# Relative-position attention on Trainium2: full-row matmuls, and weights by distance by skewed reads and TensorE transposes

## The chip, the cores and the metric

The kernel runs on all 8 cores of one Trainium2 chip; each core computes one sequence of the batch, with its own copy of the program. The time is device microseconds of the slowest core, lower is better. The profile is of one execution, on its slowest core (core 1).

## What is computed

A pre-norm transformer layer on x of 8 x 2048 x 1024, float32: attention with learned relative positions, then a mixture of 8 experts with one expert for each token. Cut to what matters here:

```python
qkv = layernorm(x) @ w_attn                 # 16 heads of 64
rel = tril(t[:, None] - t[None, :])         # the distance, t = 0..2047
att = (q @ k.T) / 8 + einsum('btd,tsd->bts', q, embk[rel])
att = softmax(where(causal, att, -inf))
y   = att @ v + einsum('bts,tsd->btd', att, embv[rel])
x   = x + y @ w_proj
x   = x + gate * expert(layernorm(x))       # top 1 of 8, relu, 1024 -> 2048 -> 1024
```

The tables embk and embv have 1024 rows and a distance past their end takes the last row. So the kernel subtracts that row from the tables, adds it to v, and handles only the nearest 1024 distances by table.

## The kernel before

Each core has three stages: the qkv projection, attention with the output projection, and routing with the experts. Everything is written with explicit semaphores; each engine runs its own program in order.

**Attention** goes through 256 steps. Step v is one head of one tile of 128 queries: tile i = v // 16, head h = v % 16. A tile i has i + 1 blocks of 128 keys and min(i + 1, 8) blocks of distances. `attention_order()` writes out one list of work items by hand, and every engine's program walks that same list and does its own part of each item, so the list is the order on each engine. Its items, with the lines of the profile:

- `r`: q times the table of distances, up to 512 columns at a time (TensorE L904, from `ekr_sb`), ten steps ahead; ScalarE copies the result to `prv_sb` (L601).
- `rw`, `rd`: for a pair of heads, SyncE writes that to a table `rs` in memory (L494) and reads it back skewed, each row one element further (L504), so that `rel_sb` is by key.
- `qk`: q times k (L909), in chunks of 512 keys; VectorE adds `rel_sb` and keeps the row's extreme (L732). In both kinds of matmul head h takes the 64 rows of its parity in `q_sb`, `k_sb` and `ekr_sb`.
- `exp`: ScalarE's exponential into `p_sb`, four steps deep (L612).
- `t`, `av`: groups of up to 8 blocks of `p_sb` are transposed by TensorE into one of two PSUM banks (L865), copied to one of three slots of `pt_sb` by VectorE or, each third group, by ScalarE (L651), and multiplied with v one group later (L925).
- `pw`, `bt`, `yrel`: the weights by distance. SyncE writes the pair's weights skewed into a table `bm` (L513), reads them back with two transposing DMAs into `bt_sb` (L522), and TensorE multiplies them with `evr_sb`, eight steps behind (L933), into the same PSUM sums.
- `ys`, `xl`, `yt`, `proj`, `nsc`, `norm`, `xst`, `xt`, `lg`: once a tile, scaling, output projection (L948), residual, norm and router logits. `xl` loads x for the residual into one of two buffers.

A wait on SyncE holds every later DMA of that list. POOL loads the first expert's w1 behind the last `qk` (L1059), and its w2 when all `av` are done (L1063).

Of the kernel before, what the change touches and what calls it, by code (L numbers as in the profile page):

```python
# [16 lines left out]
T = 2048  # L17
# [13 lines left out]
Y_LAG = 8  # L31
NB = 15
# [47 lines left out]

def attention_order():
# [4 lines left out]
    pending = None  # L86
    for n in range(NV + Y_LAG + 20):
        keys = range(len(chunks((n // 16 + 1) * 128)) if n < NV else 0)
        ahead = range(len(chunks(distances((n + R_AHEAD) // 16))) if n + R_AHEAD < NV else 0)
        groups = range((n - 2) // 128 + 1 if 0 <= n - 2 < NV else 0)  # L90
        for c in range(4):
            if c in keys:
                order.append(("qk", n, c))
            if c in ahead:
                order.append(("r", n + R_AHEAD, c))
            if c == 0 and 0 <= n - 1 < NV:
                order.append(("exp", n - 1, 0))
            if c in groups:
                order.append(("t", (n - 2, c), 0))
                if pending:  # L100
                    order.append(("av", pending, 0))
                pending = (n - 2, c)
        if n == NV + 2:
            order.append(("av", pending, 0))
        w = n - Y_LAG
        if 0 <= w < NV:
            order.append(("yrel", w, 0))
            if w % 8 == 7:
                order.append(("ys", w // 16, w % 16 // 8))
# [27 lines left out]
def build():  # L137
# [57 lines left out]
    with ExitStack() as gctx:  # L195
# [7 lines left out]
        onesm_sb = E(nc.sbuf_tensor("onesm_sb", [128, 128], BF16))  # L203
# [5 lines left out]
        ekr_sb = E(nc.sbuf_tensor("ekr_sb", [128, ND], BF16))  # L209
        evf_sb = E(nc.sbuf_tensor("evf_sb", [128, 64], F32))  # L210
# [6 lines left out]
        xt_sb = E(nc.sbuf_tensor("xt_sb", [128, 2 * C], F32))  # L217
# [21 lines left out]
        s_tab = sem("s_tab")  # L239
        s_exp = sem("s_exp")  # L240
# [3 lines left out]
        s_yr = sem("s_yr")  # L244
# [29 lines left out]
        with ExitStack() as actx:  # L274
# [20 lines left out]
            bt_sb = A(nc.sbuf_tensor("bt_sb", [128, 6 * ND], BF16))  # L295
# [8 lines left out]
        with ExitStack() as fctx:  # L304
# [12 lines left out]
            oh_sb = A(nc.sbuf_tensor("oh_sb", [128, 128], BF16))  # L317
            r16_sb = A(nc.sbuf_tensor("r16_sb", [128, 5 * 16], F32))
# [4 lines left out]
            widx_sb = A(nc.sbuf_tensor("widx_sb", [128, NB], U32))  # L323

# [7 lines left out]
        def xt(i):  # L332
            return xt_sb[:, (i % 2) * C:(i % 2 + 1) * C]
# [12 lines left out]
        def qT(v):  # L346
            i, h = divmod(v, 16)
            return q_sb[64 * (h % 2):64 * (h % 2) + 64, i * XW + h // 2 * 128:i * XW + (h // 2 + 1) * 128]

        def kT(v, a, b):  # L350
            h = v % 16
            return k_sb[64 * (h % 2):64 * (h % 2) + 64, h // 2 * T + a:h // 2 * T + b]
# [15 lines left out]
        def bt(v):  # L368
            o = v % 6 * ND
            return bt_sb[:, o:o + ND]  # L370
# [94 lines left out]
        def sync_prog(sp):  # L465
# [15 lines left out]
            for kind, u, b in stage2:  # L481
# [25 lines left out]
                elif kind == "pw":  # L507
# [3 lines left out]
                    if u >= NSLOT:  # L511
                        sp.wait_ge(s_bt[(u - NSLOT) % 3], count(u - NSLOT, 3, 32))
# [685 lines left out]
```

## Time and profile before

| | us |
|---|---|
| median of 3 runs | 2196.49 |
| runs | 2184.93, 2196.49, 2198.93 |
| span of the profiled execution, slowest core | 2192.9 |
| that execution's own time | not given apart from the three runs |
| spans of the eight cores | 2110.6 to 2192.9 |
| TensorE busy | 1700.7 (78%) |
| ScalarE busy | 826.3 (38%) |
| VectorE busy | 746.2 (34%) |
| POOL busy | 239.8 (11%) |

The rows of the section below are read so: PE is TensorE's matmuls, PEld its weight loads, DVE is VectorE, ACT ScalarE, SPq the queue of SyncE that issues DMAs. A window's clock is the mean of the clock that TensorE was granted in it, 1.00 for 2.4 GHz and 0.50 for 1.2 GHz. The DMA share is the summed time of the packets over 16 engines; packets overlap, so it can pass 1. In a timeline, the bracket at a row's end is the idle time before it and what ended it. Since matmuls are pipelined, the start of one to the start of the next says more than a row's own duration.

### The profile page before, as it was taken

How to read it: one execution, taken by the hardware profiler on the slowest of the kernel's cores; microseconds unless marked ns; L12 is line 12 of the kernel's file. 1: busy time of each engine (PE TensorE's matmuls, PEld its weight loads, DVE VectorE, ACT ScalarE, POOL GpSimd, SP SyncE). 2: the span in 40 equal slices, each digit the busy share in tenths (PEclk: the TensorE clock that was granted, in tenths of full speed). 3: DMA queues.
4: the chain of work that ended last, by engine and by line, in shares of the span. 5: the costliest groups of instructions: out<-in, count | busy, mean ns of one | idle time of the engine just before them, and what ended most of it. 6: DMA issues, size and time to landing. Idle time of an engine off the chain costs nothing.

```text
span 2192.9 us, 36813 instructions; the slowest of 8 cores (2110.6 to 2192.9 us)
## 1 busy us (share of the span) xinstructions
PE 1700.7 (78%) x11533; PEld 933.1 (43%) x11533; DVE 746.2 (34%) x1913; ACT 826.3 (38%) x1506; POOL 239.8 (11%) x266
## 2 busy tenths in 40 slices
PE   1999467899988999989898889812098709888897
PEld 0444123444444444445454445511065406555553
DVE  3221233454554555555555655612000100000011
ACT  1332245566664555555554645410022102121210
POOL 5000000000000000000000000003123403333331
PEclk9999555555565555555555655665599959989998
DMA  9217457999999999988687776593969999268630
GB/s 183 68 55 246 81 131 175 215 230 235 266 253 248 229 218 228 197 181 205 177 178 177 187 177 167 143 177 114 181 100 177 186 181 200 67 97 143 106 71 22
DMA packets 406875, 365.72 MB, mean 167 GB/s; under 512 B 282559, under 2 KB 323663, under 8 KB 398498
## 3 DMA queue, kind: packets, MB, share of 16 engines
q1 hardware_dynamic: 373682, 265.60, 52.4%
q0 software_dynamic: 33008, 97.77, 23.5%
q8 instruction: 102, 1.67, 0.4%
q14 instruction: 83, 0.68, 0.1%
HBM read 358.84 MB, written 151.79 MB: 233 GB/s over the span
## 4 chain that ended last, share of the span: by engine, by line
PE 64%; issue 8%; DMA 7%; another core or an unknown queue 6%; SPq 6%; ACT 4%; DVE 4%; POOL 1%; DVEq 0%; ACTq 0%; POOLq 0%
PE ps_s L1011 11%; PE ps_s L909 9%; PE ps_t L865 9%; PE ps_s L889 5%; PE ps_s L904 5%; PE ps_y L989 5%; PE ps_t L989 5%; SPq L522 5%; PE ps_y L925 4%; PE ps_s L948 4%; PE ps_y L933 3%; PE ps_s L884 3%; DMA bm<-p_sb 2%; DVE s_sb L732 2%
## 5 line engine op out<-in xcount | busy, mean ns | idle before, releaser
L601 ACT CAST prv_sb<-ps_s 128x512 bf16<-128x512 f32 (+3 forms) x448 | 240.1, 540 | 436.3 <-PE ps_s L904 378.1
L1011 PE MATMUL ps_s<-xb_sb,w_sb 128*128 128x256 bf16 x1920 | 248.7, 291 | 195.1 <-DMA xb_sb<-xs 140.9
L909 PE MATMUL ps_s<-k_sb,q_sb 64*128 64x512 bf16 (+3 forms) x640 | 314.6, 510 | 31.6 <-DVE mx_sb L732 30.1
L612 ACT ACTIVATE p_sb<-s_sb,mx_sb 128x128 bf16<-128x128 f32 (+15 forms) x256 | 308.3, 1204 | 74.4 <-DMA bm<-p_sb 40.9
L865 PEld LDWEIGHTS ps_t<-eye_sb,p_sb 128*128 128x128 bf16 x2176 | 191.0, 131 | 312.7 <-issue 312.7
L732 DVE CUSTOM_DVE_ANT_0 s_sb<-ps_s,rel_sb,mx_sb 128x512 f32<-128x512 f32 (+3 forms) x384 | 249.5, 650 | 206.3 <-PE ps_s L909 186.3
L865 PE MATMUL ps_t<-eye_sb,p_sb 128*128 128x128 bf16 x2176 | 282.6, 295 | 46.6 <-ACT p_sb L612 45.2
L640 ACT ACTIVATE hT_sb<-ps_s,b_sb 128x256 bf16<-128x256 f32 x240 | 99.0, 472 | 547.2 <-PE ps_s L1011 430.2
L1011 PEld LDWEIGHTS ps_s<-xb_sb,w_sb 128*128 128x128 bf16 x1920 | 196.3, 104 | 246.7 <-issue 213.8
L904 PE MATMUL ps_s<-ekr_sb,q_sb 64*128 64x512 bf16 (+3 forms) x448 | 245.0, 548 | 17.3 <-ACT prv_sb L601 16.2
L925 PE MATMUL ps_y<-v_sb,pt_sb 128*128 128x64 bf16 x2176 | 182.5, 236 | 52.1 <-ACT pt_sb L651 38.5
L732 DVE CUSTOM_DVE_ANT_0 s_sb<-ps_s,rel_sb 128x512 f32<-128x512 f32 (+3 forms) x256 | 163.6, 639 | 160.9 <-ACT p_sb L612 74.7
L845 DVE SCALAR_TENSOR_TENSOR xg_sb<-ps_t,meta_sb,xg_sb 128x512 f32<-128x512 f32 x30 | 22.5, 751 | 535.5 <-PE ps_t L991 493.6
L925 PEld LDWEIGHTS ps_y<-v_sb,pt_sb 128*128 128x128 bf16 x2176 | 153.6, 130 | 63.8 <-issue 62.9
L651 DVE COPY pt_sb<-ps_t 128x1024 bf16<-128x1024 bf16 (+7 forms) x256 | 136.7, 534 | 89.0 <-PE ps_t L865 61.7
L933 PE MATMUL ps_y<-evr_sb,bt_sb 128*128 128x64 bf16 x1600 | 125.0, 234 | 51.4 <-DMA bt_sb<-bm 51.3
L933 PEld LDWEIGHTS ps_y<-evr_sb,bt_sb 128*128 128x128 bf16 x1600 | 88.9, 122 | 142.0 <-issue 138.6
L1059 POOL DMA_DIRECT2D w_sb<-w x4 | 2.1, 544 | 1196.3 <-PE ps_s L909 1196.3
L889 PE MATMUL ps_s<-xnT,wqkv_sb 128*128 128x512 bf16 x512 | 114.3, 383 | 7.7 <-ACT xnT L582 7.7
L989 PE MATMUL ps_y<-w_sb,hT_sb 128*128 128x512 bf16 x480 | 108.8, 380 | 0.0
L989 PE MATMUL ps_t<-w_sb,hT_sb 128*128 128x512 bf16 x480 | 108.7, 379 | 0.0
L948 PE MATMUL ps_s<-wproj_sb,yT_sb 128*128 128x512 bf16 x256 | 88.1, 521 | 25.9 <-ACT yT_sb L620 25.9
(123 smaller groups left out, 1220.8 us busy)
## 6 DMA issues: line engine op xcount, KB each, us to landing
rs<-prv_sb SPq DMA_DIRECT2D x72, 512.0 KB, 3.5
rel_sb<-rs SPq DMA_DIRECT2D x64, 576.0 KB, 5.1
bm<-p_sb SPq DMA_DIRECT2D x64, 576.0 KB, 5.4
xt_sb<-x SPq DMA_DIRECT2D x32, 512.0 KB, 4.9
x_spill<-xt_sb SPq DMA_DIRECT2D x16, 512.0 KB, 4.8
w_sb<-w POOLq DMA_DIRECT2D x8, 1024.0 KB, 29.4
xs<-fill_sb SPq DMA_DIRECT2D x30, 260.0 KB, 4.8
wqkv_sb<-w_attn POOLq DMA_DIRECT2D x24, 256.0 KB, 22.1
```

The costliest lines, as they stand in the source:

```text
L601: act.copy(prv(u, a, e), ps_s[k][:, 0:e - a]).then_inc(s_free[k], 1)
L612: act.activation(pw(u, 0, n), s_sb[:, u % 2 * T:u % 2 * T + n], AF.Exp, bias=neg_max(u, last), scale=-1.0, accum_out=sums(u)).then_inc(s_e ...
L732: dve.tensor_tensor_reduce(s_sb[:, u % 2 * T + a:u % 2 * T + e], ps_s[k][:, 0:e - a], bias, -1.0, 3.0e38 if b == 0 else neg_max(u, b - 1), ...
L865: ins = pe.transpose(ps_t[k][:, cb * 128:(cb + 1) * 128], src[:, cb * 128:(cb + 1) * 128], eye_sb[:])
L889: ins = pe.matmul(ps_s[k][:], wqkv_sb[:, wcol:wcol + 128], xnT[:, xcol:xcol + 512], start=(kk == 0), stop=(kk == 7))
L904: pe.matmul(ps_s[k][:, 0:e - a], qT(u), ekr_sb[half:half + 64, ND - nd + a:ND - nd + e], start=True, stop=True).then_inc(s_full[k], 1)
L909: pe.matmul(ps_s[k][:, 0:e - a], qT(u), kT(u, a, e), start=True, stop=True).then_inc(s_full[k], 1)
L925: ins = pe.matmul(ps_y[h // 8][:, (h % 8) * 64:(h % 8 + 1) * 64], pt_sb[:, o + j * 128:o + (j + 1) * 128], v_sb[:, col:col + 64], start=(o ...
L933: ins = pe.matmul(ps_y[h // 8][:, (h % 8) * 64:(h % 8 + 1) * 64], bt(u)[:, j * 128:(j + 1) * 128], evr_sb[:, (8 - nt + j) * 64:(9 - nt + j ...
L948: ins = pe.matmul(ps_s[k][:], yT_sb[:, kk * 128:(kk + 1) * 128], wproj_sb[:, kk * C + dc * 512:kk * C + (dc + 1) * 512], start=(kk == 0), ...
L989: pe.matmul(ps_o[2 * half + dc], hT(n, m)[:, half * 128:(half + 1) * 128], w2(q, m, m + 1)[:, dc * 512:(dc + 1) * 512], start=(m == 0), st ...
L1011: ins = pe.matmul(ps_s[m // 2 % 4][:, m % 2 * 256:m % 2 * 256 + 256], w1(q, kk, kk + 1)[:, m * 128:(m + 1) * 128], xb(n)[:, kk * 256:(kk + ...
```

## The change

**Rows.** `ekr_sb` becomes twice as wide: its first half has the table in rows 0 to 63 and zeros below, the second half the reverse, so that `r` takes all 128 rows of a head pair of `q_sb` and picks the head by the half of the table. For `qk`, POOL copies each half-tile of 8 heads into `qz_sb`, whose other rows are zero; k is taken with all 128 rows of the pair.

**Weights by distance.** `pw` writes the weights plainly; `bt` reads a pair with one skewed DMA into `pd_sb`, by distance. TensorE transposes them as a further group of the step, number 2 (`FAR`), eight steps behind; the group goes through the same PSUM banks, copies and `pt_sb` slots as the others, and is multiplied with `evr_sb`. `yrel` is gone.

**Order.** A product follows two groups behind its transposes, not one. Of four copies ScalarE makes one. x has one buffer in attention instead of two; some small buffers move, and `onesm_sb` is set later.

The core of the diff:

```diff
+P_LAG = 2
+FAR = 2
+def products(key):
+    v, g = key
+    out = [("av", key, 0)]
+    if g == FAR and v % 8 == 7:
+        out.append(("ys", v // 16, v % 16 // 8))
+    return out
 def attention_order():
...
-        groups = range((n - 2) // 128 + 1 if 0 <= n - 2 < NV else 0)
+        groups = [(n - 2, g) for g in range((n - 2) // 128 + 1 if 0 <= n - 2 < NV else 0)]
+        if 0 <= n - Y_LAG < NV:
+            groups.append((n - Y_LAG, FAR))
...
+            if c < len(groups):
+                order.append(("t", groups[c], 0))
+                made.append(groups[c])
+                if len(made) > P_LAG:
+                    order += products(made.pop(0))
...
+        def q_alone(v):
+            o = (v // 8 % 2) * C + v % 8 * 128
+            return qz_sb[:, o:o + 128]
...
+        def by_scalar(key):
+            return grp_no[key] % 4 == 3
...
                 elif kind == "pw":
...
-                    sp.dma_start(out=AP(bm.tensor, slot + WR - 1 - nn, dram_skew),
+                    sp.dma_start(out=AP(bm.tensor, slot + 128, [[WR, 128], [128 * WR, 2], [1, nn]]),
...
                 elif kind == "bt":
...
-                        sp.wait_ge(s_yr, 2 * u - 4)
-                    for hh in range(2):
...
-                                     in_=bm[row:row + 128, 128 + ND - nd:128 + ND], transpose=True
+                        tbank_ready(sp, ("t", (2 * u - 5, FAR)))
+                    sp.dma_start(out=AP(pd_sb[:].tensor, (u % 3) * 2 * ND, [[6 * ND, 128], [ND, 2], [1, nd]]),
+                                 in_=AP(bm.tensor, slot + 129 + i * 128 - lo - nd, [[WR + 1, 128], [128 * WR, 2], [1, nd]])
...
                 elif kind == "xl":
-                    if i >= 2:
-                        sp.wait_ge(s_spill[i % 2], 16 * (i // 2))
-                        sp.wait_ge(s_xn2, i - 1)
+                    if i >= 1:
+                        sp.wait_ge(s_spill[(i - 1) % 2], 16 * ((i - 1) // 2 + 1))
+                        sp.wait_ge(s_xn2, i)
...
-            dve.memset(onesm_sb[:], 1.0).then_inc(s_ms, 1)
+            dve.memset(ekr_sb[:], 0.0).then_inc(s_ms, 1)
-            dve.memset(gap_sb[:], 0.0).then_inc(s_ms, 1)
+            dve.memset(qz_sb[:], 0.0).then_inc(s_ms, 1)
...
                 elif kind == "r":
-                    pe.matmul(ps_s[k][:, 0:e - a], qT(u), ekr_sb[half:half + 64, ND - nd + a:ND - nd + e],
+                    pe.matmul(ps_s[k][:, 0:e - a], q_pair(u), ekr_sb[:, o + a:o + e],
...
                 elif kind == "qk":
-                    pe.matmul(ps_s[k][:, 0:e - a], qT(u), kT(u, a, e), start=True, stop=True).then_inc(s_full[k], 1)
+                    if u % 8 == 0 and b == 0:
+                        pe.wait_ge(s_qz, 2 * (u // 8 + 1))
+                    pe.matmul(ps_s[k][:, 0:e - a], q_alone(u), k_pair(u, a, e), start=True, stop=True).then_inc(s_full[k], 1)
                 elif kind == "t":
+                    if g == FAR:
+                        pe.wait_ge(s_bt[v // 2 % 3], count(v // 2, 3))
+                        transposes(("t", u), pd(v), blocks(u))
...
+            for g in range(NV // 8):
+                i = g // 2
+                if g >= 2:
+                    v = 8 * (g - 1) - 1
+                    bank_ready(gp, ("qk", v, len(key_chunks(v)) - 1))
+                for half in range(2):
+                    gp.tensor_copy(qz_sb[...], q_sb[...]).then_inc(s_qz, 1)
```

On TensorE, one step of tile 8 before (buffers are numbered):

```order
L909 MATMUL ps_s0<-k_sb,q_sb 128x512
L904 MATMUL ps_s2<-ekr_sb,q_sb 128x512
L865 MATMUL ps_t0<-eye_sb,p_sb 128x128 x8
L925 MATMUL ps_y0<-v_sb,pt_sb 128x64
L909 MATMUL ps_s1<-k_sb,q_sb 128x512
L904 MATMUL ps_s3<-ekr_sb,q_sb 128x512
L865 MATMUL ps_t1<-eye_sb,p_sb 128x128
L925 MATMUL ps_y0<-v_sb,pt_sb 128x64 x8
L909 MATMUL ps_s0<-k_sb,q_sb 128x128
L933 MATMUL ps_y0<-evr_sb,bt_sb 128x64 x8
```

and one step of that tile now:

```order
L940 MATMUL ps_s0<-k_sb,qz_sb 128x512
L933 MATMUL ps_s2<-ekr_sb,q_sb 128x512
L894 MATMUL ps_t0<-eye_sb,p_sb 128x128 x8
L966 MATMUL ps_y1<-v_sb,pt_sb 128x64
L940 MATMUL ps_s1<-k_sb,qz_sb 128x512
L933 MATMUL ps_s3<-ekr_sb,q_sb 128x512
L894 MATMUL ps_t1<-eye_sb,p_sb 128x128
L966 MATMUL ps_y0<-evr_sb,pt_sb 128x64 x8
L940 MATMUL ps_s0<-k_sb,qz_sb 128x128
L894 MATMUL ps_t0<-eye_sb,pd_sb 128x128 x8
```

The products with `evr_sb` now read `pt_sb`, and a group of eight transposes of `pd_sb` stands ahead of each step's end; each product follows two groups of transposes behind its own.

On VectorE, one step of tile 9 before in which ScalarE has no copy; L732 is the score reduction and L651 the copy:

```order
L732 ISA s_sb,mx_sb<-ps_s1,rel_sb 128x512
L732 ISA mx_sb 128x1
L651 COPY pt_sb<-ps_t0 128x1024
L732 ISA s_sb,mx_sb<-ps_s0,rel_sb,mx_sb 128x512
L732 ISA mx_sb 128x1
L651 COPY pt_sb<-ps_t1 128x256
L732 ISA s_sb,mx_sb<-ps_s1,rel_sb,mx_sb 128x256
L732 ISA mx_sb 128x1
```

and such a step now, where these are L760 and L675:

```order
L760 ISA s_sb,mx_sb<-ps_s0,rel_sb 128x512
L760 ISA mx_sb 128x1
L675 COPY pt_sb<-ps_t1 128x1024
L760 ISA s_sb,mx_sb<-ps_s1,rel_sb,mx_sb 128x512
L760 ISA mx_sb 128x1
L675 COPY pt_sb<-ps_t0 128x256
L760 ISA s_sb,mx_sb<-ps_s0,rel_sb,mx_sb 128x256
L760 ISA mx_sb 128x1
L675 COPY pt_sb<-ps_t1 128x1024
```

Three copies stand where there were two, the third of them of the transposed weights by distance.

On SyncE, the DMAs of a pair of heads in the late tiles before, from one `rs` write to the next:

```order
L494 DMA rs<-prv_sb 128x2x1024
L504 DMA rel_sb<-rs 128x2x1152
L513 DMA bm<-p_sb 128x2x1152
L522 DMA_TRANSPOSE bt_sb<-bm 128x8x128 x2
L494 DMA rs<-prv_sb 128x2x1024
```

and now:

```order
L521 DMA rs<-prv_sb 128x2x1024
L531 DMA rel_sb<-rs 128x2x1152
L540 DMA bm<-p_sb 128x2x1152
L547 DMA pd_sb<-bm 128x2x1024
L521 DMA rs<-prv_sb 128x2x1024
```

The two transposing reads became one plain read of both heads.

## Rows read from the trace of the kernel before

**Rows 1.** Windows: us, busy PE, PEld, DVE, ACT, POOL, clock, DMA share, GB/s.

```profile
245.00:299.00 54.00, 25.11 (x141) 12.80 (x141) 14.57 (x72) 23.19 (x87) 0.00 (x0) 0.50 0.40 87
299.00:497.00 198.00, 161.21 (x1090) 80.87 (x1090) 89.40 (x267) 111.19 (x266) 0.00 (x0) 0.57 0.89 201
497.00:878.00 381.00, 346.64 (x2522) 180.00 (x2523) 197.50 (x539) 222.58 (x380) 0.00 (x0) 0.56 1.03 238
878.00:1391.00 513.00, 458.80 (x3445) 250.13 (x3443) 294.52 (x758) 277.45 (x385) 0.00 (x0) 0.57 0.77 183
1391.00:1437.00 46.00, 38.96 (x400) 25.52 (x400) 28.08 (x67) 22.02 (x24) 2.12 (x4) 0.70 0.60 121
1437.00:1589.00 152.00, 11.60 (x94) 6.82 (x91) 12.95 (x39) 3.10 (x5) 30.02 (x32) 0.52 0.79 157
```

**Rows 2.** Windows of both clocks, in the same columns.

```profile
600.00:624.00 24.00, 24.00 (x171) 12.13 (x170) 12.83 (x31) 16.64 (x29) 0.00 (x0) 0.50 1.13 253
636.00:649.00 13.00, 11.45 (x152) 6.84 (x152) 10.01 (x26) 11.44 (x21) 0.00 (x0) 1.00 1.10 255
1202.00:1211.00 9.00, 8.21 (x69) 4.88 (x68) 4.74 (x13) 4.60 (x7) 0.00 (x0) 0.50 0.94 226
1203.00:1204.00 1.00, 1.00 (x9) 0.29 (x7) 0.12 (x1) 0.00 (x0) 0.00 (x0) 0.50 1.04 406
1212.00:1217.00 5.00, 4.47 (x58) 2.76 (x56) 4.23 (x12) 4.20 (x7) 0.00 (x0) 1.00 0.60 199
```

**Rows 3.** TensorE timeline: start, us, line, shape, count, idle before.

```profile
602.22 1.04 PE L865 MATMUL ps_t<-eye_sb,p_sb 128*128 128x128 bf16 x8
603.04 0.64 PE L925 MATMUL ps_y<-v_sb,pt_sb 128*128 128x64 bf16 x8
...
626.57 5.87 PE L948 MATMUL ps_s<-wproj_sb,yT_sb 128*128 128x512 bf16 x16 [1.41 <-ACT yT_sb L620]
632.37 0.39 PE L909 MATMUL ps_s<-k_sb,q_sb 64*128 64x512 bf16 x1
...
632.90 0.62 PE L865 MATMUL ps_t<-eye_sb,p_sb 128*128 128x128 bf16 x8
633.36 0.40 PE L925 MATMUL ps_y<-v_sb,pt_sb 128*128 128x64 bf16 x8
633.69 0.39 PE L909 MATMUL ps_s<-k_sb,q_sb 64*128 64x512 bf16 x1
...
652.89 1.01 PE L865 MATMUL ps_t<-eye_sb,p_sb 128*128 128x128 bf16 x8 [2.74 <-ACT p_sb L612]
...
1210.34 1.04 PE L865 MATMUL ps_t<-eye_sb,q_sb 128*128 128x128 bf16 x8
```

**Rows 4.** The SyncE queue's timeline in the first band.

```profile
322.15 2.41 SPq L522 DMA_TRANSPOSE bt_sb<-bm  x2
...
327.04 2.42 SPq L522 DMA_TRANSPOSE bt_sb<-bm  x2
```

**Rows 5.** Copies out of PSUM by shape: count, busy us, mean ns.

```profile
L651 DVE COPY pt_sb<-ps_t 128x1024 bf16<-128x1024 bf16 x106 | 73.2, 690 | 57.8 <-PE ps_t L865 36.4 <-PE ps_y L925 21.1
...
L651 DVE COPY pt_sb<-ps_t 128x512 bf16<-128x512 bf16 x22 | 9.3, 423 | 3.9 <-PE ps_t L865 3.4
...
L651 ACT COPY pt_sb<-ps_t 128x1024 bf16<-128x1024 bf16 x54 | 54.1, 1002 | 8.0 <-PE ps_t L865 7.4 <-PE ps_y L925 0.6
```

**Rows 6.** DMA issues of the page: count, KB each, median us to landing.

```profile
rel_sb<-rs SPq DMA_DIRECT2D x64, 576.0 KB, 5.1
bm<-p_sb SPq DMA_DIRECT2D x64, 576.0 KB, 5.4
```

**Rows 7.** POOL's timeline: the cast nearest to a copy of q.

```profile
34.70 1.03 POOL L1045 CAST btab_sb<-bt_sb 8x1024 bf16<-8x1024 f32 x1
```

**Rows 8.** TensorE's timeline in the tail, with the wait ahead.

```profile
1483.05 1.01 PE L933 MATMUL ps_y<-evr_sb,bt_sb 128*128 128x64 bf16 x16 [45.95 <-DMA bt_sb<-bm]
```

**Rows 9.** DMA issues from 1430 to 1600 us: last write of weights.

```profile
bm<-p_sb SPq DMA_DIRECT2D x1, 576.0 KB, 18.5
```

More of the change, by code:

```diff
@@ L85, in attention_order @@
     order += [("rw", u, 0) for u in range(R_AHEAD // 2)] + [("rd", 0, 0), ("rd", 1, 0)]
-    pending = None
+    made = []
     for n in range(NV + Y_LAG + 20):
@@ L97, in attention_order @@
                 order.append(("exp", n - 1, 0))
[L98 to L109, printed above, removed]
+            if c < len(groups):
[3 more added lines that the diff above has]
+                    order += products(made.pop(0))
+        if n >= NV + Y_LAG:
+            while made:
+                order += products(made.pop(0))
         if n % 2 == 1:
@@ L366, in pw, with pd, blocks @@
             return p_sb[:, o + a:o + b]
-        def bt(v):
+        def pd(v):
             o = v % 6 * ND
-            return bt_sb[:, o:o + ND]
+            return pd_sb[:, o:o + ND]
+        def blocks(key):
+            v, g = key
+            i = v // 16
+            return distances(i) // 128 if g == FAR else min(8, i + 1 - 8 * g)
+        def by_scalar(key):
+            return grp_no[key] % 4 == 3
         def sums(v):
@@ L645, in copy_group @@
             n = grp_no[key]
-            v, g = key
-            w = min(8, v // 16 + 1 - 8 * g) * 128
+            w = blocks(key) * 128
             k = tbank_ready(eng, ("t", key))
@@ L696, in vector_prog @@
                         dve.wait_ge(s_const, NCONST)
-                        dve.tensor_scalar(ekr_sb[:], ekr32, ekr32[:, 0:1], None, ALU.subtract).then_inc(s_tab, 1)
+                        dve.wait_ge(s_ms, N_MS)
+                        for half in range(2):
+                            rows = slice(64 * half, 64 * half + 64)
+                            dve.tensor_scalar(ekr_sb[rows, half * ND:(half + 1) * ND], ekr32[rows, :], ekr32[rows, 0:1], None,
+                                              ALU.subtract).then_inc(s_tab, 1)
                         dve.tensor_tensor(evr_sb[:].rearrange("p (n d) -> p n d", d=64),
@@ L734, in vector_prog @@
                                              neg_max(u, b)).then_inc(s_free[k], 1)
-                elif kind == "t" and grp_no[u] % 3 != 2:
+                elif kind == "t" and not by_scalar(u):
                     copy_group(dve, dve.tensor_copy, u)
@@ L919, in tensor_prog @@
                     opens = h % 8 == 0 and g == 0
+                    closes = h % 8 == 7 and g == FAR
                     if opens and i >= 1:
@@ L922, in tensor_prog @@
                     o = (grp_no[u] % 3) * 1024
[L923 to L924 removed]
+                    nb = blocks(u)
+                    for j in range(nb):
+                        if g == FAR:
+                            right = evr_sb[:, (8 - nb + j) * 64:(9 - nb + j) * 64]
+                        else:
+                            col = (8 * g + j) * C + h * 64
+                            right = v_sb[:, col:col + 64]
                         ins = pe.matmul(ps_y[h // 8][:, (h % 8) * 64:(h % 8 + 1) * 64], pt_sb[:, o + j * 128:o + (j + 1) * 128],
[L926 removed]
+                                        right, start=(opens and j == 0), stop=(closes and j == nb - 1), skip_group_check=True)
                     ins.then_inc(s_av, 1)
[L928 to L936 removed]
                 elif kind == "yt":
@@ L1055, in gpsimd_prog @@
                 gp.dma_start(out=wproj_sb[:, k * C:(k + 1) * C], in_=w_proj[k * 128:(k + 1) * 128, :]).then_inc(s_wp, 16)
+            for g in range(NV // 8):
[3 more added lines that the diff above has]
+                    bank_ready(gp, ("qk", v, len(key_chunks(v)) - 1))
+                for half in range(2):
+                    rows = slice(64 * half, 64 * half + 64)
+                    o = i * XW + g % 2 * 512
+                    gp.tensor_copy(qz_sb[rows, g % 2 * C:(g % 2 + 1) * C].rearrange("r (p e t) -> r p e t", e=2, t=128)[:, :, half, :],
+                                   q_sb[rows, o:o + 512].rearrange("r (p t) -> r p t", t=128)).then_inc(s_qz, 1)
             bank_ready(gp, ("qk", NV - 1, len(key_chunks(NV - 1)) - 1))
```

85 lines of the change are left out of this document (38 added, 47 removed).

## The prediction

> **What bounds the kernel now.** I read the stages first [rows 1]. The attention stage runs from 245 to 1437 us. I cut it where an output projection starts, so that each band holds whole tiles: 299 to 497 us (64 steps of one head, query tiles about 1 to 4), 497 to 878 (80 steps, tiles 5 to 9) and 878 to 1391 (80 steps, tiles 10 to 14). In the last two TensorE is busy for 346.64 of 381 and 458.80 of 513 us, 91% and 89%, while VectorE has 197.50 and 294.52 and ScalarE 222.58 and 277.45. TensorE bounds them, at a mean granted clock of 0.56 and 0.57: nearly all of it at the lower level, 1.2 GHz. The projection stage before and the expert stage behind are not touched.
>
> The windows show why that is odd [rows 2]: from 600 to 624 us TensorE is busy without a gap, and the clock stays at 0.50. The timeline shows what moves it [rows 3]. Sixteen projection matmuls of 128 rows (626.57, 5.87 us in all) end at 2.4 GHz. The attention mix behind them then runs at 1.00 although TensorE is busy for only 11.45 of 13.00 us (636 to 649 [rows 2]), and is back at 1.2 GHz after a wait of 2.74 us (652.89). The burst that lifts the clock differs from the dense stretch that doesn't in its rows: in the stretch, the matmuls on k_sb and ekr_sb use 64 of 128. In a few places the mix rises with no projection near: 1202 to 1211 us is at 0.50, eight more transposes are run (q_sb, 1210.34), and 1212 to 1217 is at 1.00 [rows 2, 3]. So transposes seem to count as work.
>
> The first band is different: TensorE is busy for 161.21 of 198 us. SyncE issues the reads and writes of one pair of heads every 4.89 us there, from 322.15 to 327.04, and 2.41 us of that go into issuing two DMA transposes [rows 4]. A pair is two steps, so SyncE alone asks for 2.4 of the band's 3.1 us a step.
>
> **The change, part by part.**
>
> *64 rows become 128.* A matmul streams the same columns, so at an equal clock this costs TensorE nothing. If the row count held the clock, the bands now run near 1.00. Prices there [rows 3]: a matmul of query by key and one by distance, 512 columns each, take 632.90 - 632.37 = 0.53 us; eight transposes 633.36 - 632.90 = 0.46; eight products 633.69 - 633.36 = 0.33.
>
> *TensorE gains 1600 transposes,* one for each 128 by 128 block of a step's distances, eight a step from tile 7 on. A step of the middle band then has some 2.5 key chunks, 2 distance chunks, 16.5 transposed blocks and as many products: 4.5 x 0.265 + 16.5 x (0.46 + 0.33) / 8 = 1.19 + 1.63. A tile's own 16 projection matmuls and 16 transposes add (16 x 0.265 + 2 x 0.46) / 16 = 0.32. Together 3.1 us, 248 us for 80 steps.
>
> *The copies out of PSUM grow by one group a step.* VectorE had 2 of 3, and now has 3 of 4. The bands' groups go from 64 to 128, 120 to 200 and 160 to 240; VectorE's copies from 43 to 96, 80 to 150, 107 to 180, ScalarE's from 21 to 32, 40 to 50, 53 to 60. At 0.42 us (four blocks) in the first band and 0.69 (eight, the most) in the others [rows 5], VectorE comes to 89.40 + 22 = 112, 197.50 + 48 = 246 and 294.52 + 50 = 345 us. At 1.00 us, the most, ScalarE comes to 122, 233 and 285. Behind a new copy on VectorE stands the next score reduction. TensorE is held by a copy only two groups later, at the next transposes into the same PSUM bank; the products, now two groups behind, come after that and add no wait.
>
> *DMA.* Two transposing reads a pair become one plain skewed read, like the one into rel_sb (5.1 us to land [rows 6]); the skewed write of the weights (5.4) becomes plain. SyncE sheds about 2 us a pair, which frees the first band. The new read waits for transposes that are an iteration old; behind it SyncE has the next pair's write and read, which are due four iterations later. The bytes stay: 238 GB/s x 381 us = 90.7 MB in the middle band [rows 1]. Plain traffic alone reached 406 GB/s in one microsecond [rows 2]; at that rate it takes 223 us and hides; at today's 238 nothing is gained in that band. I take the end that shows this very traffic, and price the other below.
>
> *POOL's 64 copies of q.* The nearest row has 1.03 us for 1024 columns [rows 7]: at most 66 us in all, on an engine with nothing to do in the bands [rows 1], each some eight steps before its use. The first four stand beside ten distance matmuls and their round trip through memory; uncovered they would cost 4 us. The larger memsets at the start lie before TensorE's first work, the smaller clearing of bm is off the path, and with one x buffer for two the next load still comes 12 steps after the spill that it waits for. Nothing for each.
>
> **Sum.** The fullest engine of each band: 122 (ScalarE), 248 (TensorE, VectorE has 246), 345 (VectorE), together 715 us. None will be full: in the stretch at 1.00 the fullest, ScalarE, had 11.44 of 13.00 us, 88% [rows 2]. 715 / 0.88 = 812 us against 198 + 381 + 513 = 1092: **280 us saved**. Of the 54 us ahead I take 8 off (most is a fixed start), of the 46 behind 11, at the third band's ratio. Then the tail: TensorE waits 45.95 us for the last transposing reads [rows 8], which come beside the first expert weights. The new read is plain, but a plain write must land before it, and in that stretch a transfer of its size took 18.5 us to land [rows 9]. Bounds 0 and 46; I take 20, since the weights still come. The first half-load of w2 now waits for the last distance product and starts that much later; the first expert's second product, which reads it, is over 100 us away [rows 1]. In all 280 + 8 + 11 + 20 = 319 us. The profiled span is 2192.9 us, no time of its own is given for that execution, and the median of the runs lies 3.6 above it. I keep those 3.6: 2196.5 - 319 = 1877.5, **about 1878 us**.
>
> **Rivals.**
> - *Forecast, 0.60.* The clock is up nearly throughout. At 91% of the fullest engine, as TensorE is now in the middle band, and with 46 us won in the tail: 715 / 0.91 = 786, so 1878 - 26 - 26 = 1826; copies priced by two thirds of the most take 17 / 0.91 = 18 more off the last band, 1808. At 78%, if four engines as close as this hold each other up: 917, so 1983.
> - *Memory becomes the bound, 0.20.* If plain traffic holds 270 GB/s, between 238 and 406 and nearer to the first, the middle band needs 90.7 MB / 270 = 336 us instead of 282; the last, with 183 x 513 = 93.9 MB, 348, less than its 392. 54 us more: 1932. For it speaks a DMA share of 1.03 in the middle band; against it, that this share holds the transposing reads, which go.
> - *The clock swings, 0.11.* A wait like that before 652.89 ended the fast stretch. If such waits keep half of the bands' time low, they take the mean of 812 and the 1250 below: 1031, so 1878 + 219 = 2097.
> - *The clock stays at 1.2 GHz: slower, 0.07.* Rows of zeros, or transposes, might not lift it. TensorE stays the bound and carries 1600 more transposes, eight in 603.04 - 602.22 = 0.82 us [rows 3]: 26 us in the first band (256), 66 in each of the others (640). (161 + 26) / 0.91 + (347 + 66) / 0.91 + (459 + 66) / 0.89 = 205 + 454 + 590 = 1250 us, 158 more than now; less the tail's 20, 2196.5 + 138 = **2334 us**. It turns the sign when about 73% of the bands' time is low: 812 + 0.73 x 438 = 1132, the 1092 of now and the 39 us of the other terms. Against it stands the rise after 1210.34, whose transposes multiply by a matrix that is nearly all zeros.
>
> The Trainium skill, "TensorE: Matmul & The Clock Gate", Part 4: PE-mode transpose, says that the faster clock does not engage for transposes, since they don't count as busy in the same way. By that rule the added transposes dilute the mix and this last rival holds, with its 2334 us; the rise after 1210.34 us in this trace speaks against the rule, though in a few such places only.
>
> **Numbers.** Likeliest: 1878. The range takes in the forecast's own ends and the memory rival: **1808 to 1990 us**; the two clock rivals (0.18) lie outside. Faster by over 1%: 0.60 + 0.20 + 0.11 = 0.91; within 1%, about what a measurement of this kernel can tell from no change: 0.02; slower by over 1%: 0.07.
>
> **What will show it.** A granted clock above 0.9 in the bands if the first step is right, near 0.55 if the last rival is. Bands of about 139, 282 and 392 us. VectorE busy for about 246 and 345 us in the last two, ScalarE for 233 and 285: these hold whatever the clock does. No transposing issues of 1.2 us each on SyncE. The 46 us before the last distance products down to about 26. If the clock is up and the middle band is above 330 us with a DMA share near 1, memory has taken over. If the busy times are right and the bands much longer than they, the waits between engines were undersized, and 0.88 is the wrong step.

## The result, and the profile after

The changed kernel takes **1918.24 us** (median; 1917.6 to 1921.11), 0.876 of the time before (95% interval 0.8721 to 0.88). The forecast was 1878, the range 1808 to 1990. The slowest core's span fell from 2192.9 to 1919.6 us. Where the text below gives the times of a run, executions in which one die had a lower clock are left out.

The page of the profile after; its second line has the busy us of each engine, its share of the span and its instructions.

```profile
span 1919.6 us, 41297 instructions; the slowest of 8 cores (1825.8 to 1919.6 us)
...
PE 1388.8 (72%) x13133; PEld 887.0 (46%) x13133; DVE 830.0 (43%) x2139; ACT 839.4 (44%) x1538; POOL 278.8 (15%) x330
```

The windows of the same stages, with the columns of [rows 1]: us, busy PE, PEld, DVE, ACT, POOL, clock, DMA share, GB/s. The cuts lie where the same projections start, and at the experts' first matmul; only the cut between the two windows ahead of the experts differs (1437 is where TensorE's wait in the tail begins, 1213 where the last projection starts), so these two are taken together.

```profile
245.00:285.00 40.00, 26.70 (x161) 15.92 (x162) 17.97 (x88) 23.30 (x89) 3.66 (x6) 0.50 0.66 148
285.00:449.00 164.00, 121.77 (x1318) 79.29 (x1316) 105.89 (x320) 112.94 (x276) 9.75 (x16) 0.90 0.78 242
449.00:750.00 301.00, 237.83 (x3117) 165.32 (x3118) 228.75 (x609) 227.80 (x390) 12.19 (x20) 0.96 0.92 296
750.00:1140.00 390.00, 292.04 (x4085) 213.04 (x4083) 316.27 (x831) 281.52 (x392) 10.97 (x18) 0.97 0.76 243
1140.00:1213.00 73.00, 37.73 (x561) 29.35 (x562) 35.62 (x81) 24.99 (x27) 4.26 (x8) 0.82 0.63 153
1213.00:1311.00 98.00, 8.10 (x49) 4.06 (x47) 12.17 (x38) 2.09 (x4) 27.75 (x28) 0.52 0.92 187
1311.00:1919.00 608.00, 485.28 (x2940) 295.07 (x2940) 45.04 (x60) 99.00 (x240) 175.55 (x175) 0.88 0.65 123
```

Against [rows 1], the three bands went from 198, 381 and 513 us to 164, 301 and 390: 237 us of the span's 273.3. The clock in them rose from about 0.57 to 0.90, 0.96 and 0.97. The start gave 14 us (54 to 40) and the stretch from the last full band to the experts 27 (46 + 152 to 73 + 98); the expert stage takes 5 us more (603.9 to 608.6), which can't be told from nothing: the run with light writes below, which edits nothing in that stage, has 553 us there on the same core. No engine is full in the bands: the fullest has 121.77 of 164, 237.83 of 301 and 316.27 of 390 us, shares of 0.74, 0.79 and 0.81 where I had put 0.88.

Two rows from elsewhere in the trace after: TensorE's wait in the tail, and the issue of the new read on SyncE in the first band.

```profile
1202.38 1.01 PE L894 MATMUL ps_t<-eye_sb,pd_sb 128*128 128x128 bf16 x8 [21.67 <-DMA pd_sb<-bm]
```

```profile
326.61 0.36 SPq L547 DMA_DIRECT2D pd_sb<-bm  x1
```

The wait that was 45.95 us [rows 8] is 21.67, and the read of the weights by distance costs SyncE 0.36 us where the two transposes of [rows 4] cost 2.41.

### The profile page after: what moved, and what is told of

Read it like the earlier page. It is cut to its first block, busy times and chain, and to the rows that moved or that the text cites. A ratio compares the mean times of both kernels' runs of the same rounds, so it can differ in the third digit from the quotient of the medians.

```text
span 1919.6 us, 41297 instructions; the slowest of 8 cores (1825.8 to 1919.6 us)
## 1 busy us (share of the span) xinstructions
PE 1388.8 (72%) x13133; PEld 887.0 (46%) x13133; DVE 830.0 (43%) x2139; ACT 839.4 (44%) x1538; POOL 278.8 (15%) x330
## 4 chain that ended last, share of the span: by engine, by line
PE 53%; issue 15%; DMA 14%; ACT 6%; DVE 6%; another core or an unknown queue 3%; POOL 1%; SPq 1%; DVEq 0%; ACTq 0%; POOLq 0%
PE ps_s L1044 13%; PE ps_t L894 8%; PE ps_s L918 6%; PE ps_y L1022 6%; PE ps_t L1022 5%; DMA bm<-p_sb 4%; PE ps_s L980 4%; DMA rs<-prv_sb 4%; PE ps_s L940 3%; PE ps_s L913 3%; DMA xb_sb<-xs 3%; PE ps_y L966 2%; ACT p_sb L637 2%; PE ps_s L933 2%
## 5 line engine op out<-in xcount | busy, mean ns | idle before, releaser
L675 DVE COPY pt_sb<-ps_t 128x1024 bf16<-128x1024 bf16 (+7 forms) x480 | 262.7, 549 | 75.9 <-PE ps_t L894 60.3
L940 PE MATMUL ps_s<-k_sb,qz_sb 128*128 128x512 bf16 (+3 forms) x640 | 227.3, 357 | 78.1 <-DVE mx_sb L760 70.7
L760 DVE CUSTOM_DVE_ANT_0 s_sb<-ps_s,rel_sb,mx_sb 128x512 f32<-128x512 f32 (+3 forms) x384 | 247.4, 644 | 20.6 <-DVE mx_sb L760 16.3
L894 PE MATMUL ps_t<-eye_sb,p_sb 128*128 128x128 bf16 x2176 | 190.9, 224 | 58.0 <-ACT p_sb L637 41.5
L894 PEld LDWEIGHTS ps_t<-eye_sb,p_sb 128*128 128x128 bf16 x2176 | 144.4, 99 | 160.1 <-issue 128.1
L760 DVE CUSTOM_DVE_ANT_0 s_sb<-ps_s,rel_sb 128x512 f32<-128x512 f32 (+3 forms) x256 | 163.2, 638 | 80.1 <-ACT p_sb L637 47.5
L894 PE MATMUL ps_t<-eye_sb,pd_sb 128*128 128x128 bf16 x1600 | 137.6, 225 | 78.3 <-ACT pt_sb L675 45.7
L933 PE MATMUL ps_s<-ekr_sb,q_sb 128*128 128x512 bf16 (+3 forms) x448 | 167.5, 375 | 21.4 <-ACT prv_sb L626 20.2
L894 PEld LDWEIGHTS ps_t<-eye_sb,pd_sb 128*128 128x128 bf16 x1600 | 102.8, 100 | 116.0 <-issue 104.1
L675 ACT COPY pt_sb<-ps_t 128x1024 bf16<-128x1024 bf16 (+7 forms) x160 | 125.5, 785 | 37.5 <-PE ps_t L894 32.5
L966 PE MATMUL ps_y<-v_sb,pt_sb 128*128 128x64 bf16 x2176 | 129.9, 195 | 0.0
L940 PEld LDWEIGHTS ps_s<-k_sb,qz_sb 128*128 128x128 bf16 x640 | 62.9, 99 | 97.5 <-issue 91.5
```

The lines of the kernel that those rows point to most:

```text
L675: copy(pt_sb[:, (n % 3) * 1024:(n % 3) * 1024 + w], ps_t[k][:, 0:w]).then_inc(s_tfree[k], 1)
L760: dve.tensor_tensor_reduce(s_sb[:, u % 2 * T + a:u % 2 * T + e], ps_s[k][:, 0:e - a], bias, -1.0, 3.0e38 if b == 0 else neg_max(u, b - 1), ...
L894: ins = pe.transpose(ps_t[k][:, cb * 128:(cb + 1) * 128], src[:, cb * 128:(cb + 1) * 128], eye_sb[:])
L933: pe.matmul(ps_s[k][:, 0:e - a], q_pair(u), ekr_sb[:, o + a:o + e], start=True, stop=True).then_inc(s_full[k], 1)
L940: pe.matmul(ps_s[k][:, 0:e - a], q_alone(u), k_pair(u, a, e), start=True, stop=True).then_inc(s_full[k], 1)
L966: ins = pe.matmul(ps_y[h // 8][:, (h % 8) * 64:(h % 8 + 1) * 64], pt_sb[:, o + j * 128:o + (j + 1) * 128], right, start=(opens and j == 0) ...
```

## The experiments

All bands below are core 1's, cut at the same projections. The level is the changed kernel: 164, 301, 390, together 855 us. "Light" runs write only a part of the data to memory; their result leaves out most of the bias and of the weights by distance.

| run | time, us | bands, us | sum | clock in the bands |
|---|---|---|---|---|
| 64 rows again | 1980 | 198, 321, 408 | 927 | 0.58, 0.88, 0.93 |
| 128 rows only | 2059 | 192, 348, 410 | 950 | 0.73, 0.86, 0.89 |
| products one group behind | 1965 | 174, 321, 424 | 919 | 0.86, 0.96, 0.94 |
| light writes | 1881 | 151, 276, 390 | 817 | 0.95, 0.99, 0.98 |
| projection split | 1851; 1856 again | 146, 290, 372 | 808 | 0.95, 0.96, 0.98 |
| split and light | 1827 | 138, 267, 374 | 779 | 0.98, 0.99, 0.97 |

The bands are compared rather than the times: what lies behind them takes 779 us on core 1 of the changed kernel and 721 to 764 in the other runs, though they edit nothing in the expert stage. The bands hold on the other cores too. On the eight cores the changed kernel's sums are 846 to 858 us, and against them, core by core, 64 rows cost 65 to 106, the rows without the rest 94 to 135, the lag 48 to 70; light writes give back 27 to 39, the split 38 to 48, both 70 to 81.

**What each part of the change is worth.** Three runs take one part back each. First the rows:

```diff
-pe.matmul(ps_s[k][:, 0:e - a], q_pair(u), ekr_sb[:, o + a:o + e],
+pe.matmul(ps_s[k][:, 0:e - a], q_pair(u)[half_of(u), :], ekr_sb[half_of(u), o + a:o + e],
-pe.matmul(ps_s[k][:, 0:e - a], q_alone(u), k_pair(u, a, e), ...
+pe.matmul(ps_s[k][:, 0:e - a], q_pair(u)[half_of(u), :], k_pair(u, a, e)[half_of(u), :], ...
```

> The changed kernel, but the products of queries with the distance table and with the keys take 64 rows again; the transposes of both kinds of weights stay on TensorE, the plain skewed reads stay, products stay two groups behind. Theory 1, the rows raise the clock: over the three bands (164, 301 and 390 us of the changed kernel) the granted clock falls from 0.90, 0.96, 0.97 to 0.5 to 0.75, TensorE is the fullest engine of each band, and the time is 2100 to 2300 us. Rival, the transposes and the packed order raise the clock: it stays at 0.9 or more in bands 2 and 3, the time stays within 30 us of 1918.

1980 us. Windows of its three bands:

```profile
283.00:481.00 198.00, 182.73 (x1320) 103.70 (x1321) 110.17 (x320) 117.64 (x276) 9.75 (x16) 0.58 0.71 205
481.00:802.00 321.00, 282.09 (x3115) 172.27 (x3113) 231.16 (x609) 229.69 (x390) 12.19 (x20) 0.88 0.86 276
802.00:1210.00 408.00, 346.86 (x4085) 219.75 (x4085) 320.94 (x831) 283.26 (x392) 10.97 (x18) 0.93 0.73 233
```

Neither theory holds. In band 1, which has the fewest blocks to transpose, the clock falls back to 0.58 and TensorE is the bound again (182.73 of 198). In bands 2 and 3 it keeps 0.88 and 0.93 with 64-row score products. With the rest of the change in place, the rows are worth 72 us of the bands, 34 of them in band 1.

Next the rows alone, with the transposing DMAs, the old order (products one group behind) and each third copy on ScalarE:

```diff
-                if len(made) > P_LAG:
-                    order += products(made.pop(0))
...
+                if pending:
+                    order.append(("av", pending, 0))
+                pending = (n - 2, c)
...
-sp.dma_start(out=AP(pd_sb[:].tensor, ...), in_=AP(bm.tensor, ..., [[WR + 1, 128], ...
+for hh in range(2):
+    ...
+    sp.dma_start(out=bt(2 * u + hh)[:, 0:nd].rearrange("p (k t) -> p k t", t=128),
+                 in_=bm[row:row + 128, 128 + ND - nd:128 + ND], transpose=True)
```

> The kernel before, but with the 128 rows for both score products (and the queries' padded copies on GpSimd); the weights by distance still go through the transposing DMAs and the products stay one group behind. Theory 1, the clock and the removal of the transposing DMAs are both needed: the clock rises to 0.85 or more in the bands, but SyncE's queue holds them, so the bands together end 60 to 200 us later than the changed kernel's 855 us, time 1980 to 2120 us. Rival, the rows alone give nearly all: bands within 40 us of 855, time 1900 to 1960 us. Second rival: without the transposes on TensorE the clock stays below 0.8 and the time is above 2100 us.

2059 us, ratio to the kernel before 0.9429 (0.9335 to 0.9522). Its bands:

```profile
298.00:490.00 192.00, 129.51 (x1090) 75.50 (x1090) 88.14 (x267) 110.26 (x265) 9.75 (x16) 0.73 0.92 205
490.00:838.00 348.00, 226.38 (x2521) 146.73 (x2521) 193.11 (x539) 219.36 (x380) 12.19 (x20) 0.86 1.12 255
838.00:1248.00 410.00, 291.33 (x3445) 198.61 (x3445) 282.28 (x758) 273.54 (x385) 10.97 (x18) 0.89 1.02 235
```

The time and the 95 us above the changed kernel's bands are theory 1's, and so is the clock in bands 2 and 3; in band 1 it reaches only 0.73. The rows alone buy some 6%. The DMA share is 0.92, 1.12 and 1.02 and no engine is above 0.71 of a band, but that the transposing DMAs hold all of the rest is not shown. TensorE's waits in band 3 of this run (us in total, times, longest):

```profile
PE ps_y L953 <- ACT pt_sb L672: 57.0, 26, 4.4
PE ps_y L953 <- DVE pt_sb L672: 18.5, 28, 2.6
```

These are products that wait for the copies that they read, one group behind. For the transposing reads themselves TensorE waits 1.0 us in all three bands; ScalarE waits 43 and 74 us in bands 1 and 2 for writes to land, and under 4 in band 3.

Last the lag, `P_LAG = 2` to `P_LAG = 1`:

> The changed kernel with the products one group behind the transposes instead of two. If the second group of distance is what covers the copy out of PSUM (0.55 us on VectorE, 0.79 us on ScalarE on the mean), TensorE waits for up to 0.5 us more at each of the 512 groups or so: 1940 to 2050 us. If the score products between two groups cover the copy already, or the bands are held elsewhere: 1905 to 1930 us.

1965 us, ratio 0.9005 (0.8919 to 0.909): the lag is worth 64 us of the bands. Waits of TensorE in band 3 of this run (us in total, times, longest), and then in the changed kernel's:

```profile
PE ps_y L966 <- ACT pt_sb L675: 53.6, 37, 2.2
PE ps_y L966 <- DVE pt_sb L675: 33.2, 41, 2.4
```

```profile
PE ps_s L940 <- DVE mx_sb L760: 46.6, 54, 1.8
PE ps_t L894 <- ACT pt_sb L675: 34.6, 27, 1.8
```

One group behind, the products (ps_y) wait 86.8 us for the copies they read. Two behind, none of these waits is left; 34.6 us of waiting for ScalarE's copies stand at the transposes instead, where the copy frees the bank.

This run also tells what the transposing DMAs cost, since the run with the rows alone has its products one group behind as well and differs otherwise by little more than ScalarE's share of the copies: its bands are 18 and 27 us longer in bands 1 and 2, and 14 shorter in band 3. So the way from 1092 to 855 us can be gone in three steps: 142 for the rows, 31 for the weights by distance over TensorE (on the other cores 36 to 87), 64 for the lag. In band 1 neither the rows nor the rest is worth much by itself (192 and 198 us of 198); together they give 164.

**Where the bands' missing 43 us are.** The prediction had 812 for the bands, the run has 855. Two suspects: transfers, and engines that wait for each other. For the first, both writes were cut to 128 columns a row, and the tables filled with zeros at the start:

```diff
-slot + 128 + ND - nd, [[WR, 128], [128 * WR, 2], [1, nd]]
+slot + 128 + ND - nd, [[WR, 128], [128 * WR, 2], [1, 128]]
-slot + 128, [[WR, 128], [128 * WR, 2], [1, nn]]
+slot + 128, [[WR, 128], [128 * WR, 2], [1, 128]]
```

> The changed kernel, but the two writes to device memory (scores by distance, weights) carry 128 columns of each row instead of up to 1152; the reads stay whole. So most of the bias and of the weights by distance is left out of the result. Theory A, bands 1 and 2 are held by the transfers (DMA share 0.78 and 0.92, at 242 and 296 GB/s): both bands shorten to near 0.85 of the fullest engine, 164 to 140 us or less and 301 to 275 us or less; band 3 (share 0.76) stays within 8 us of 390. Rival B, the engines hold each other in program order (copy, exponential, projections): the bands stay within 6 us of 164, 301 and 390 us, though the DMA share falls to near 0.5.

Theory A in direction: 13 us in band 1, 25 in band 2, none in band 3. Transfers do cost in the first two bands. But with the DMA share at 0.70 in band 2, the fullest engine's share is still only 0.83 (228.15 of 276). Is it the landing time of a write, or the amount of traffic? More room for the data that waits to be written tells:

```diff
-o = v % 4 * T
+o = v % 8 * 1024 if v < 128 else v % 4 * T
-o = v % 4 * ND
+o = v % 8 * 512 if v < 64 else v % 4 * ND
```

> The changed kernel with eight places instead of four for the weights of a head (heads below 128) and for its scores by distance (heads below 64), in the same memory: ScalarE's exponential and copy wait for the write of eight heads ago instead of four. Theory 1, in bands 1 and 2 the landing time of a write (5 to 8 us) behind four places is what costs: the waits on those writes (12.1 and 4.3 us in band 1, 9.2 and 8.3 us in band 2) go, band 1 falls from 164 to 145 to 155, band 2 from 301 to 285 to 292: 1885 to 1905 us. Theory 2, the 16 DMA engines are full there (share 0.92, over 1.0 in most stretches of 5 us of band 2), and more places only let the same bytes queue: the waits move to the reads, bands within 5 us, 1910 to 1925 us.

Theory 2: 1900 us, ratio 0.8724 (0.864 to 0.8809), bands 159, 299 and 393, no change that can be told. ScalarE's waits in bands 1 and 2 of this run:

```profile
ACT prv_sb L631 <- DMA rs<-prv_sb: 25.9, 21, 2.3
...
ACT p_sb L648 <- DMA bm<-p_sb: 0.3, 1, 0.3
```

The wait on the weights' write has gone (12.7 us in the changed kernel), the other has grown (21.3 to 25.9): the same bytes queue elsewhere.

The second suspect is seen at a projection of the changed kernel (timeline of TensorE, VectorE and ScalarE; the bracket is the idle time before, and what ended it):

```profile
499.78 1.01 ACT L645 COPY yT_sb<-ps_t 128x1024 bf16<-128x1024 bf16 x1 [0.30 <-PE ps_t L894]
...
501.04 3.61 PE L980 MATMUL ps_s<-wproj_sb,yT_sb 128*128 128x512 bf16 x16 [1.41 <-ACT yT_sb L645]
503.04 0.69 DVE L783 TENSOR_TENSOR xt_sb<-ps_s,xt_sb 128x512 f32<-128x512 f32 x1 [3.09 <-PE ps_s L980]
...
504.76 0.69 DVE L783 TENSOR_TENSOR xt_sb<-ps_s,xt_sb 128x512 f32<-128x512 f32 x1 [1.04 <-PE ps_s L980]
...
505.18 0.59 ACT L626 CAST prv_sb<-ps_s 128x512 bf16<-128x512 f32 x1 [4.39 <-PE ps_s L933]
```

TensorE first waits 1.41 us for its input, then works 3.61 us on the projection alone; VectorE stands still for 4.13 us in all and ScalarE for 4.39. So the two halves were put into two steps, the first a step behind the transposes:

```diff
-            elif e == 2:
-                order += [("yt", i, 0), ("proj", i, 0)]
+            elif e == 2:
+                order.append(("yt", i, 0))
+            elif e in (3, 4):
+                order.append(("proj", i, e - 3))
```

> The changed kernel with the two halves of each tile's projection in two successive steps, the first a step behind the transposes of its input, instead of both at once at the end of one step. At each of the 16 projections VectorE and ScalarE now stand still for about 4 us (3.09 and 1.04 us, and 4.39 us, at 500 to 505 us). If that is what keeps bands 2 and 3 at 0.82 of their fullest engine even with light transfers, 2 to 3 us come back at each: 1875 to 1895 us, band 3 from 390 to 375 to 382. If the other waits grow instead: 1910 to 1930 us.

1847 and 1856 us. Bands, and VectorE and ScalarE behind the two halves of the same projection:

```profile
279.00:425.00 146.00, 114.22 (x1326) 76.00 (x1325) 104.19 (x321) 112.44 (x274) 9.75 (x16) 0.95 0.88 267
425.00:715.00 290.00, 235.46 (x3143) 165.33 (x3141) 228.91 (x612) 229.29 (x394) 12.19 (x20) 0.96 0.99 313
715.00:1087.00 372.00, 289.26 (x4097) 214.16 (x4095) 317.82 (x834) 281.55 (x392) 10.97 (x18) 0.98 0.81 255
```

```profile
478.07 0.69 DVE L785 TENSOR_TENSOR xt_sb<-ps_s,xt_sb 128x512 f32<-128x512 f32 x1 [1.74 <-PE ps_s L983]
...
478.48 0.59 ACT L627 CAST prv_sb<-ps_s 128x512 bf16<-128x512 f32 x1 [0.35 <-PE ps_s L936]
...
481.87 0.69 DVE L785 TENSOR_TENSOR xt_sb<-ps_s,xt_sb 128x512 f32<-128x512 f32 x1 [0.90 <-PE ps_s L983]
...
482.29 0.59 ACT L627 CAST prv_sb<-ps_s 128x512 bf16<-128x512 f32 x1 [1.71 <-PE ps_s L936]
```

The stall is halved, not gone: VectorE waits 1.74 and 0.90 us for the two halves where it waited 3.09 and 1.04, ScalarE 0.35 and 1.71 where it waited 4.39. 18, 11 and 18 us come back, 47 in all, over 14 projections: 3.4 us each. In band 2 the DMA share is now 0.99. Both together:

> The projection's halves in two steps, and the two writes to device memory with 128 columns of each row (so most of the bias and of the weights by distance is left out of the result). It tells what the transfers cost once the stall at the projections is gone. If the 16 DMA engines hold band 2 there (share 0.99): band 2 from 290 to 260 to 268, band 1 from 146 to 136 to 142, band 3 stays at 372. If the lighter transfers only covered the same stall: band 2 stays above 280 us, band 1 above 144.

```profile
279.00:417.00 138.00, 112.13 (x1328) 75.05 (x1327) 103.32 (x320) 112.28 (x276) 9.76 (x16) 0.98 0.73 186
417.00:684.00 267.00, 227.81 (x3139) 162.15 (x3138) 227.31 (x612) 227.91 (x394) 12.20 (x20) 0.99 0.73 202
684.00:1058.00 374.00, 292.35 (x4106) 217.19 (x4104) 317.76 (x835) 282.19 (x392) 10.98 (x18) 0.97 0.54 149
```

The first theory, nearly to the number: once the stall is cut the transfers cost 8 and 23 us in bands 1 and 2, and nothing in band 3. Stall and transfers account for 76 us of 855.

**A better version.** Band 3 has VectorE as its fullest engine, so copies were moved to ScalarE:

```diff
-return grp_no[key] % 4 == 3
+v, g = key
+return (v + g) % 3 == 0 if v >= 128 else grp_no[key] % 4 == 3
```

> The changed kernel with every third copy of transposed weights on ScalarE instead of every fourth, for heads from 128 on (band 3 and the last 16 heads of band 2). VectorE is the fullest engine of band 3, 316.27 of 390 us, ScalarE has 281.52. If VectorE holds that band: 20 copies of about 0.55 us move, VectorE 316 to 304, band 3 390 to 374 to 380, 1903 to 1912 us. If the two hold each other in program order, so that the sum of their work counts and not the fuller one: no change, 1912 to 1925 us, or up to 10 us slower.

> The two edits that each gave time, together: the projection's halves in two steps, and every third copy on ScalarE for heads from 128 on. If they add: band 3 from 372 (projection alone) to 362 to 366 us, bands 1 and 2 as with the projection alone (146 and 290), 1838 to 1862 us. If the stall of VectorE at the projections was what the copies relieved: band 3 stays at 370 to 374 us, 1847 to 1871 us.

Alone it gives 1903 us, ratio 0.8694 (0.8602 to 0.8786), not told apart from the changed kernel, with band 3 at 385, between the two theories. With the projection split, nothing: 1857 us, ratio 0.8515 (0.8452 to 0.8579), band 3 at 374, though VectorE has 308.49 there instead of 317.82. ScalarE has 296.94 instead of 281.55:

```profile
727.00:1101.00 374.00, 286.65 (x4098) 211.23 (x4097) 308.49 (x814) 296.94 (x410) 10.98 (x18) 0.99 0.80 253
```

So VectorE's load alone does not set band 3 there; whether ScalarE's added work took back what VectorE's gave, this run doesn't tell. A last try let SyncE read the weights by distance a pair later (`Y_LAG = 10`, and the read of pair m - 3 in place of m - 2):

> As the run before it, and SyncE issues the read of the weights by distance one pair of heads later (their transposes ten steps behind instead of eight), so that it stands less behind the landing of the write (27 us of waiting in bands 1 and 2 of the changed kernel). If that wait on SyncE delays the other transfers: bands 1 and 2 from 146 and 290 to 140 and 280, 1825 to 1850 us. If the 16 DMA engines are full (share 0.99 in band 2 with the projection split) the order of the issues does not matter: within 5 us of the run before it in both bands.

1867 and 1874 us; bands 1 and 2 (151, 302) against 154 and 294: no gain. Band 3 grew to 386, but there this run is no clean test: with the other lag the rule of thirds puts two of a step's three copies on ScalarE at once, and none in one step of three.

The changed kernel once more beside these runs, and the version with the split projection alone in five rounds:

> The changed kernel itself, unchanged, on the same chip as the three runs that follow it: 1905 to 1930 us, and on core 1 bands of about 164, 301 and 390 us. It is the level from which they are read.

> The version with the projection's halves in two steps once more, timed in five rounds against the kernel before, since two of its first four runs could not be compared. If the 49 us that its bands saved on core 1 (47 in the sum of 808 against 855) are lasting: 1845 to 1865 us, ratio to the kernel before 0.845 to 0.855, all of the interval under the changed kernel's 0.8721. If the first runs were lucky: 1880 us or more, the interval reaching 0.87.

1901 and 1922 us; and **1855.5 us** (1841.7 to 1860.5), ratio to the kernel before **0.8499** (0.8425 to 0.8573), faster than the changed kernel by the whole of both intervals.

## Why the prediction was right or wrong

**The clock: the level right, the cause half.** It is 0.90 to 0.97 in the bands, as forecast, and the rival with the clock at 1.2 GHz is out. But I put the rise down to the rows. With the rows alone the clock is 0.73, 0.86 and 0.89; with 64 rows and the rest of the change 0.58, 0.88 and 0.93: either brings most of it in bands 2 and 3, and both are needed in band 1. Fewer waits are not what lifts it with 64 rows, as three windows of that run show:

```profile
429.00:478.00 49.00, 49.00 (x371) 29.10 (x370) 29.05 (x83) 32.71 (x68) 2.44 (x4) 0.50 0.80 230
811.00:828.00 17.00, 17.00 (x134) 10.73 (x133) 11.10 (x29) 10.06 (x16) 0.00 (x0) 0.50 0.66 210
828.00:844.00 16.00, 14.19 (x187) 9.06 (x185) 13.36 (x37) 13.44 (x20) 1.22 (x2) 1.00 0.84 268
```

In band 1 TensorE works 49 us without a gap at 0.50. In band 3 the clock rises at 828, behind 17 us without a gap and 26 us after the last projection began, and stays up although gaps follow. The mix differs: 158 transposes to 56 score products in the first window, 62 to 15 in the second. Whether the transposes lift it or the 128-row products that go with them, no run separates.

The Trainium skill, "TensorE: Matmul & The Clock Gate", Part 4: PE-mode transpose, has the faster clock not engage for transposes. No run here has transposes alone, so none tests that sentence by itself; what the prediction's last rival made of it, that added transposes dilute the mix and hold the clock low, did not happen: with them and 64-row score products the clock in bands 2 and 3 rose from 0.56 and 0.57 to 0.88 and 0.93.

**The step that failed: the division by 0.88.** That share came from 13 us between two projections [rows 2]. A tile has a projection in every 16 steps, and there TensorE stops for 1.4 us and VectorE and ScalarE for 4; and it was put on every band alike, though the transfers cost only the first two. The bands' real shares are 0.74, 0.79 and 0.81.

The miss of 43 us is the rest of two larger errors, and that they partly cancel is luck. The fullest engines came to 676 us (121.77 + 237.83 + 316.27), not 715; in band 1 it was TensorE and not ScalarE (112.94). At 0.88 they would have taken 768 us, so the share was wrong by 87 and the sizes by 44 the other way. Split projections and light writes, the two causes left out, give back 76 of the 87. Even then the shares are 0.81, 0.85 and 0.85, so 0.88 was not reached in any band.

**Band 3: 392 forecast, 390 measured, by the same two errors, which cancel there.** VectorE's 345 us was oversized: 316.27. The copies were counted and priced rightly (180 copies, 113.5 us in all, 48.5 more than before where I had 50), as this row of band 3 shows against 0.69 [rows 5], but their prices don't add up to busy time. The same engine's timeline shows why:

```profile
L675 DVE COPY pt_sb<-ps_t 128x1024 bf16<-128x1024 bf16 x126 | 86.6, 687 | 23.6 <-PE ps_t L894 20.0 <-PE ps_y L966 3.4
```

```profile
1022.03 0.69 DVE L675 COPY pt_sb<-ps_t 128x1024 bf16<-128x1024 bf16 x1
1022.63 0.74 DVE L760 CUSTOM_DVE_ANT_0 s_sb<-ps_s,rel_sb,mx_sb 128x512 f32<-128x512 f32 x1
```

The next instruction starts 0.60 us after the copy, not 0.69: back to back, the end of one lies under the start of the next, here by 0.09 us. In band 3 before, where VectorE had gaps, 298 us of durations (accumulator reads left out) made 294.52 us of busy time; now 345 us make 316.27. The Trainium skill, "Perfetto Trace Analysis", Optimizing Scalar/DVE Operations, says that the write-acknowledgement part of a profiled instruction overlaps with the next one; the trace agrees that the end of one overlaps with the next. In band 2 TensorE was sized at 248 and measured 237.83, VectorE at 246 and measured 228.75; ScalarE's 233 and 285 came out at 227.80 and 281.52.

**DMA: that the plain traffic costs the bands nothing was wrong in bands 1 and 2.** The traffic ran at neither 238 nor 406 GB/s but at 296 in band 2 (313 with the projection split), and it cost 23 to 25 us there. So the memory rival (1932 us) was half right: its transfers do cost time, but at a higher rate than the 270 it assumed, and by its own sign (band 2 above 330 us) it did not happen.

**The small terms.** The tail's wait fell by 24 us (20 forecast). Start and end of the attention stage gave 14 and 27 us where I had 8 and 11 + 20. TensorE waited 5.2 us in all for POOL's copies of q, where I had nothing. SyncE's transposing reads were not what held band 1 by themselves: without them, but with 64 rows, it still takes 198 us. That the products add no wait was right, and the run with one group behind shows that this rests on the lag: 64 us of the bands. The expert stage's 5 us were not forecast and lie within what that stage varies. In all, 273 us where 319 were expected: the bands lack 43, the rest 3.

**Still open:** what holds band 3 at 372 us. Lighter transfers don't move it, nor does work moved from VectorE to ScalarE. With the projection split TensorE waits there 34.2 us for VectorE's reductions and 31.5 for ScalarE's copies, and VectorE still 11.5 for the projections. What lifts the clock with 64 rows is open too.

## What to carry to other kernels

Take the share that the fullest engine can reach from a whole period, the rare burst in it included, not from its best stretch; and look for the burst first, since putting its halves into two steps was worth 47 us here. Price an instruction on an engine that will be packed by the distance from its start to the next start. When two edits each lift the same limit, take each back by itself: neither the rows nor the transposes alone explain the clock. And compare only runs that share the rest of the order: the rows alone seemed to lose 95 us to the transposing DMAs, and 64 us is what the lag is worth.

## What the runs showed of the hardware

The clock answered to light transfers too: with the writes cut, band 1 went from 0.90 to 0.95 and band 2 from 0.96 to 0.99, with the same instructions on TensorE. And a mix with 64-row score products ran at 0.88 and 0.93 in bands 2 and 3 once more transposes stood between them, where [rows 2] had a stretch of the mix without a gap at 0.50.
